# Moving routing work in the last attention step and the first expert pair in a fused attention and mixture-of-experts kernel

### Which function is being tuned?

```python
def reference(x, ctx, mask, ...):
    x = x + attention(layernorm(x), ctx, ctx, mask, wq, bq, wk, bk, wv, bv, wo, bo)
    h = layernorm(x)
    shared = (silu(h @ shared_gate) * (h @ shared_up)) @ shared_down
    probs = softmax(h @ router)
    top_probs, top_idx = top_k(probs, 2)
    coef = sum(one_hot(top_idx, 8) * top_probs[..., None], axis=2)
    routed = sum_e coef[:, e] * ((silu(h @ gate[e]) * (h @ up[e])) @ down[e])
    return x + routed + shared
```

### Which lines change?

In the last attention step, the choice of the second expert ends at block 6, and rank matmuls, their copy, the counts and the slot starts follow at blocks 8 and 9. The slot sums (`located`) come after the third tile's heads and the positions after the fourth's. The split of the first two shared weights goes to ScalarE after the tenth block and to VectorE among the heads, from GpSimd. The statistics of group 6 follow the positions, and GpSimd computes their norm before its first scatter. In the feed-forward part, the weight splits lie two per unit in units 1 to 3 and none in unit 5. The high and low part of pair 0 are formed within unit 5; unit 5's down products come after pair 0's gate and up, and the ranks, counts and starts of chunk 1 one pair later. One more tile is combined in the last unit instead of after it.

```diff
-        MEASURED_AT = {(2, 4): 0, (3, 4): 1, (4, 4): 2, (5, 4): 3, (6, 4): 4, (6, 7): 5, (7, 8): 6}
-        SUMMED_AT = {(2, 7): 0, (3, 7): 1, (4, 7): 2, (5, 7): 3, (6, 5): 4, (6, 8): 5, (7, 9): 6}
+        MEASURED_AT = {(2, 4): 0, (3, 4): 1, (4, 4): 2, (5, 4): 3, (6, 4): 4, (6, 7): 5}
+        SUMMED_AT = {(2, 7): 0, (3, 7): 1, (4, 7): 2, (5, 7): 3, (6, 5): 4, (6, 8): 5}
         NORM_AT = {2: (0,), 3: (1,), 4: (2,), 5: (3,), 6: (4, 5)}
-        ROWS_AT = {(3, 0): 0, (4, 0): 1, (5, 0): 2, (6, 0): 3, (7, 0): 4, (7, 4): 5}
+        ROWS_AT = {(3, 0): 0, (4, 0): 1, (5, 0): 2, (6, 0): 3, (7, 0): 4, (7, 2): 5}
         TURN_AT = {(3, 4): 0, (4, 4): 1, (5, 4): 2, (6, 4): 3, (7, 3): 4, (7, 7): 5}
         COPY_AT = {(3, 5): 0, (4, 5): 1, (5, 5): 2, (6, 5): 3, (7, 4): 4, (7, 8): 5}
-        LOGITS_AT = {(3, 7): 0, (4, 7): 1, (5, 7): 2, (6, 7): 3, (7, 6): 4, (7, 9): 5}
-        TAKEN_AT = {(3, 8): 0, (4, 8): 1, (5, 8): 2, (6, 8): 3, (7, 6): 4, (7, 9): 5}
-        FIRST_AT, SECOND_AT, PLACED_AT, RANKS_AT = (7, 0), (7, 1), (7, 3), (7, 4)
-        STARTED_AT, LOCATED_AT, POSITIONS_AT = (7, 5), (7, 6), (7, 7)
-        SPLIT_AT = {(7, 2): 0, (7, 3): 1}
+        LOGITS_AT = {(3, 7): 0, (4, 7): 1, (5, 7): 2, (6, 7): 3, (7, 5): 4, (7, 9): 5}
+        TAKEN_AT = {(3, 8): 0, (4, 8): 1, (5, 8): 2, (6, 8): 3, (7, 5): 4, (7, 9): 5}
+        FIRST_AT, SECOND_AT, CHOSEN_AT, PLACED_AT, RANKS_AT, STARTED_AT = (7, 0), (7, 1), (7, 6), (7, 8), (7, 9), (7, 9)
+        NSPLIT = 2
...
-            return (0, 2, 4) if g == NG - 1 else (1, 4, 7)
+            return (0, 3, 6) if g == NG - 1 else (1, 4, 7)
...
                     routing.norm(pool, g)
-            for n in SPLIT_AT.values():
-                weights_low(pool, both, n, both.w_low_ready)
...
                             routing.rows_copied(act, COPY_AT[g, j], k, ps_t[k])
-                    if (g, j) in SPLIT_AT:
-                        act.wait_ge(mt_filled, NG)
-                        act.wait_ge(xb_ready, NT)
-                        weights_high(nc, act, both, SPLIT_AT[g, j])
                 if g == 3:
...
                 if g == NG - 1:
+                    act.wait_ge(mt_filled, NG)
+                    act.wait_ge(xb_ready, NT)
+                    for n in range(NSPLIT):
+                        weights_high(nc, act, both, n)
                     routing.exps(act, 0)
...
                         routing.second(dve, 0)
+                    if (g, j) == CHOSEN_AT:
                         routing.chosen_both(dve, 0)
...
                         routing.started(dve, 0)
-                    if (g, j) == LOCATED_AT:
-                        routing.located(dve, 0)
-                    if (g, j) == POSITIONS_AT:
-                        routing.positions(dve, 0)
                     if (g, j) in MEASURED_AT:
...
                         rows_low(min(g + 2, NG), t)
+                    if g == NG - 1 and t == 0:
+                        weights_low(dve, both, 0, both.w_low_ready)
+                    if g == NG - 1 and t == 2:
+                        routing.located(dve, 0)
+                if g == NG - 1:
+                    weights_low(dve, both, 1, both.w_low_ready)
+                    routing.positions(dve, 0)
+                    dve.wait_ge(x1_ready, TG * (NG - 1))
+                    routing.measured(dve, 6)
+                    routing.summed(dve, 6)
                 if project_next:
...
                     values(g, t)
-                    if t == TG - 1 and scores_next:
+                    if t == (TG - 1 if rows_next else 1) and scores_next:
                         if rows_next:
...
         COMBINED_IN_PAIR = {PAIRS[0] + 4 + t: t for t in range(TILES[0])}
-        SHARE = (0, 0, 1, 2, 2, 2, 1, 2, 2, 1)
+        SHARE = (0, 0, 1, 2, 2, 2, 1, 2, 2, 2)
         COMBINED_IN_UNIT = {BEFORE + i: list(range(TILES[0] + sum(SHARE[:i]), TILES[0] + sum(SHARE[:i + 1])))
...
         TAKEN_AT = {2: 6, 4: 7}
-        SPLIT_AT = ((2,), (3,), (4, 5), (6, 7), (8,), (9,))
+        SPLIT_AT = ((2,), (3, 4), (5, 6), (7, 8), (9,), ())
         FIRST_AT, SECOND_AT = 4, 5
...
         def gpsimd(pool):
+            routing.norm(pool, 6)
             for t in range(NT):
                 routing.scatter(pool, xs, t)
-                if t == 2:
-                    routing.norm(pool, 6)
                 if t == 8:
...
+            def pair_high(i):
+                act.wait_ge(e_xt_filled, i + 1)
+                if i >= 2:
+                    act.wait_ge(e_gu_filled, i - 1)
+                copy(xt_hi[:, i % 2, 0:live(i)], ps_r[i % 2][:, 0:live(i)]).then_inc(e_xhi_ready, 1)
+
             def unit(n):
...
                 silu(n)
+                if n == BEFORE - 1:
+                    pair_high(0)
                 if (n, 2) in TURN_AT:
...
-            def pair_high(i):
-                act.wait_ge(e_xt_filled, i + 1)
-                if i >= 2:
-                    act.wait_ge(e_gu_filled, i - 1)
-                copy(xt_hi[:, i % 2, 0:live(i)], ps_r[i % 2][:, 0:live(i)]).then_inc(e_xhi_ready, 1)
-
             def pair_silu(i):
...
-            pair_high(0)
             for i in range(NPAIR + 2):
...
+            def pair_low(i):
+                dve.wait_ge(e_xhi_ready, i + 1)
+                v_.tensor_tensor(flat(xt_lo[:, i % 2, 0:live(i)]), flat(ps_r[i % 2][:, 0:live(i)]),
+                                 f32(flat(xt_hi[:, i % 2, 0:live(i)])), ALU.subtract).then_inc(e_xlo_ready, 1)
+
             def unit(n, first):
...
                 hidden(n)
-                if n == SECOND_AT:
-                    routing.chosen_both(dve, 1)
+                if n == BEFORE - 1:
+                    pair_low(0)
                 if m == 0 and g + 1 < NG:
...
                 hidden_low(n)
+                if n == SECOND_AT:
+                    routing.chosen_both(dve, 1)
                 if m == 0 and not first:
...
-            def pair_low(i):
-                dve.wait_ge(e_xhi_ready, i + 1)
-                v_.tensor_tensor(flat(xt_lo[:, i % 2, 0:live(i)]), flat(ps_r[i % 2][:, 0:live(i)]),
-                                 f32(flat(xt_hi[:, i % 2, 0:live(i)])), ALU.subtract).then_inc(e_xlo_ready, 1)
-
             def pair_hidden(i):
...
-            pair_low(0)
             for i in range(NPAIR + 2):
...
                     pair_hidden_low(i - 1)
-                if i == 0:
+                if i == 1:
                     routing.ranked(dve, 1, ps_u[1][:, 2 * P:])
                     routing.counted(dve, 1)
-                if i == 1:
+                if i == 2:
                     routing.started(dve, 1)
-                if i == 2:
                     routing.located(dve, 1)
...
             units(3, BEFORE, 2)
-            down(BEFORE - 1)
-
             experts, packed = {}, [None]
...
                 else:
-                    pe.wait_ge(h_ready, BEFORE)
+                    pe.wait_ge(h_ready, BEFORE - 1 + i)
                 for t in range(live(i)):
...
                     pe.wait_ge(e_hlo_ready, i - 1)
+                if i == 1:
+                    pe.wait_ge(routing.ranks_taken, 2)
                 for t in range(live(i)):
...
                 if i == 0:
+                    down(BEFORE - 1)
+                if i == 1:
                     routing.placed(pe, 1, ps_u[1][:, 2 * P:])
...
                     pair_hidden_transposed(i - 1)
```

### What does the profiler show before the change?

The page is one execution under the profiler, slowest core; times in us unless marked ns, Lnnn a source line. Parts: engine busy times, 40 slices in busy tenths (PEclk is TensorE's granted clock), DMA queues, the critical chain, the costliest instruction groups (busy, mean ns, idle before and its releaser), DMA issues.

```text
span 507.6 us, 11736 instructions
## 1 busy us (share of the span) xinstructions
PE 445.2 (88%) x4092; PEld 380.4 (75%) x4092; DVE 374.4 (74%) x943; ACT 275.8 (54%) x571; POOL 227.2 (45%) x267
## 2 busy tenths in 40 slices
PE   4977897989999999999669889689997998999993
PEld 2654875758687787877558778589997998888883
DVE  4779797888887887878675467876653577756887
ACT  4457384562766748474754465446564665554330
POOL 4726333235341422412147747006772377507771
PEclk9988998979999999999987999799998999999999
DMA  8465123153254635554221235227895698855543
GB/s 259 140 227 154 41 70 71 39 176 128 68 179 152 185 125 150 143 151 115 63 63 74 105 106 197 94 65 253 282 285 186 188 287 265 254 189 169 179 150 119
DMA packets 60975, 77.99 MB, mean 154 GB/s; under 512 B 14349, under 2 KB 42998, under 8 KB 60918
## 3 DMA queue, kind: packets, MB, share of 16 engines
q1 hardware_dynamic: 54773, 60.45, 38.9%
q0 software_dynamic: 6144, 16.79, 10.4%
HBM read 30.70 MB, written 33.92 MB: 127 GB/s over the span
## 4 chain that ended last, share of the span: by engine, by line
PE 48%; DVE 17%; ACT 11%; issue 9%; POOL 6%; DMA 5%; SPq 1%; ACTq 0%; DVEq 0%
PE ps_q L1433 11%; POOL rows_by_slot L301 6%; PE ps_q L1318 5%; PE ps_g L2161 5%; DMA region<-rows_by_slot 4%; PE ps_g L2059 3%; DVE p_lo L766 3%; DVE mx L1161 3%; PE ps_u L2059 3%; PE ps_y L2095 3%; ACT pf L1035 3%; PE ps_y L2186 2%; PE ps_r L2144 2%; ACT p_hi L1029 2%; PE ps_sc L1408 1%
## 5 line engine op out<-in xcount | busy, mean ns | idle before, releaser
L766 POOL TENSOR_TENSOR p_lo<-pf,p_hi 128x512 bf16<-128x512 f32 (+1 forms) x24 | 27.9, 1163 | 95.3 <-ACT pf L1035 95.3
L1029 ACT ACTIVATE p_hi<-ps_sc 128x512 f16<-128x512 f32 (+1 forms) x80 | 48.9, 612 | 37.6 <-PE ps_sc L1411 28.7
L2161 PE MATMUL ps_g<-wt,xt_hi 128*128 x312 | 66.2, 295 | 1.8 <-issue 0.9
L1161 DVE TENSOR_REDUCE mx<-ps_mx 128x6 f32<-128x462 f32 (+1 forms) x96 | 53.4, 578 | 10.9 <-PE ps_mx L1380 10.9
L766 DVE TENSOR_TENSOR p_lo<-pf,p_hi 128x512 bf16<-128x512 f32 (+1 forms) x56 | 42.5, 760 | 15.9 <-ACT pf L1035 15.4
L2161 PEld LDWEIGHTS ps_g<-wt,xt_hi 128*128 128x128 f32 x312 | 51.6, 192 | 2.3 <-issue 2.3
L1035 ACT ACTIVATE pf<-ps_sc 128x512 f32<-128x512 f32 (+1 forms) x80 | 49.3, 616 | 0.0
L1380 PE MATMUL ps_mx<-kmax,q_hi 128*128 128x308 f32 (+2 forms) x128 | 49.1, 444 | 0.0
L2161 PE MATMUL ps_g<-wt,xt_lo 128*128 x156 | 44.3, 284 | 0.0
L1961 DVE TENSOR_TENSOR xt_lo<-ps_r,xt_hi 128x512 fp32r<-128x512 f32 (+1 forms) x40 | 27.1, 677 | 22.7 <-ACT xt_hi L1756 22.4
L1745 POOL DMA_INDIRECT raw<-outs_by_slot,region x32 | 30.6, 955 | 28.8 <-DMA outs_by_slot<-yp 16.4
(11 more groups left out here) (235 smaller groups left out, 1431.2 us busy)
## 6 DMA issues: line engine op xcount, KB each, us to landing
rows_by_slot<-raw SPq DMA_DIRECT2D x8, 1280.0 KB, 5.3
region<-rows_by_slot SPq DMA_DIRECT2D x38, 256.0 KB, 3.4
outs_by_slot<-yp SPq DMA_DIRECT2D x38, 256.0 KB, 3.4
qpair<-q_hi SPq DMA_DIRECT2D x128, 64.0 KB, 2.0
x_res<-x_d SPq DMA_DIRECT2D x8, 512.0 KB, 6.0
qpair<-q_lo SPq DMA_DIRECT2D x64, 64.0 KB, 2.0
out_d<-x_res SPq DMA_DIRECT2D x7, 512.0 KB, 3.5
raw<-eg_d SPq DMA_DIRECT2D x8, 128.0 KB, 2.1
```

Source lines behind the costliest of these rows:

```text
L766: engine.tensor_tensor(p_lo[0:rows, j], pf[0:rows, j % NPF], p_hi[0:rows, j], ALU.subtract).then_inc(done, 1)
L1029: nc.scalar.activation(p_hi[0:rows, j], ps_sc[j % 2][0:rows], ACT.Exp)
L1161: v_.tensor_reduce(mx[:, i, h0:h1], ps_mx[n % 2][:, 0:(h1 - h0) * KEYS].rearrange("p (h k) -> p h k", k=KEYS), AX.X, ALU.max).then_inc(mx_ ...
L2161: last = mm_(ps_g[b][:, t * 2 * DE:(t + 1) * 2 * DE], x[:, b, t, k], wt[:, bass.ds(e, 1), w + k].rearrange("p o d -> p (o d)"), start=(j = ...
```

### How long did it take before?

| | before |
|---|---|
| median of 3 runs | 510.78 us (509.62 to 510.87) |
| profiled execution | 509.39 us, span 507.6 us |
| PE busy | 445.2 us (88%) |
| DVE busy | 374.4 us (74%) |
| ACT busy | 275.8 us (54%) |
| POOL busy | 227.2 us (45%) |
| the chain that ended last | PE 48%, DVE 17%, ACT 11%, issue 9%, POOL 6%, DMA 5% |

### What was expected?

Bounds: TensorE waiting behind VectorE's routing in the last attention step, then expert pairs waiting for GpSimd's scatters. Delays of 0.6 + 3 us passing nearly whole gave 510.8 + 3.5 = 514.3 us, range 510.0 to 518.0.

### Did it help?

The kernel now needs 1.6% more time.

The changed kernel took 519.89 us (median of 4 runs, 516.56 to 528.25) against 510.25 us (median of 4 runs of the kernel before); the ratio is 1.0165, with a 95% interval of 1.0116 to 1.0213. That is 8.4 us slower by the ratio, where 3.5 us were forecast. Runs disturbed by a lower clock, here the one of 528.25 us, are in the medians and ranges but outside every ratio.

The account below looks back on a forecast made before the run.

Parts of the forecast that it names:

- The last step gains 4.5 of 6 us: Last attention step: routing spread over later blocks takes back 4.5 of 6 us; values begin about 268.4, not 272.9 us.
- The first scatter comes 15.6 us after the values begin: Chunk 0's scatter, formerly at 267.45 us, follows values, splits, positions and group 6's norm; it starts at 284.0 us.
- Pair 0 is ready at 330.1 us, and the whole gain ahead of it is spent on waiting for rows: Expert pair 0 waits for chunk 0's scattered rows until 330.1 us, 0.6 us later than the 329.5 us before.
- The block puts chunk 1's positions 3 us later in relation to pair 0: Between pairs 0 and 1, unit 5's down products, VectorE's additions and later ranks and counts delay chunk 1's positions 3 us.
- The delay of chunk 1's scatter passes to the end nearly whole: Chunk 1's 32 scatters to the end: their 0.6 + 3 us delay passes through nearly whole, giving 514.3 us.
- The strongest way to a faster kernel is a last step without waits: Last step loses all waits, positions some 7 us sooner, pair 0 at 323 us: 507.5 us; chance of faster 0.14.

### Why was the prediction wrong?

The direction was right and the size was not: 514.3 us were forecast with a range up to 518.0, and the kernel took 519.9 us. The loss was forecast as 3.5 us and came out as 8.4 us by the ratio. That late rows would eat the gain and that the block around pair 0 would cost time was rightly seen; a stall ahead of both was not.

The main cause: the change starts the scatter of chunk 0 only after the heads of the last attention step, at 285.27 instead of 267.45 us, and two things that cost little or even gained with early rows became expensive. First, GpSimd computes the norm of group 7 after the ninth scattered tile. Its input was ready at 296.0 us, the norm began at 308.28 us, ScalarE waited 13.0 us for it (2.4 us before), and the shared units stood still. With this norm after the fifth tile the changed kernel took 514.95 instead of 519.9 us (5.0 us less by the ratios to the kernel before). That such a delay alone costs this much is shown from the other side: with this norm alone moved behind all of chunk 0's scatters, the kernel before took 524.35 instead of 510.9 us. Second, the high and low part of pair 0 now stand inside unit 5, ahead of unit 5's own low part on VectorE, and unit 5's down products stand behind pair 0's gates on TensorE, so unit 5 waits with pair 0 for the rows. With the earlier norm TensorE waited 10.60 us for them, and 4.50 us once this block was put back as it was as well; that kernel took 509.3 us, ratio 0.9976 to the kernel before. The two together make up the loss: 5.0 and 4.6 us by the ratios, against 8.4 us lost and 1.2 us that the last kernel lies below the kernel before. The feed-forward part alone, with early rows, took 506.8 us; with late rows added it took 519.5 us. Which part of the block costs most stays open.

- "The last step gains 4.5 of 6 us." Not shown wrong. Counted from VectorE's last work on the score maxima (237.58 us before, 238.22 after) to the first value products (272.73 and 270.04 us), the step took 35.2 us before and 31.8 us after, a gain of 3.3 us in this pair of profiles. In the three other kernels with the changed step it took 30.2 to 31.3 us. In the kernel before with a late norm and in the one with the feed-forward part alone, where the step is the old one, it took 38.5 and 37.6 us, and the logits in it ran 3.58 instead of 1.95 us at a granted clock of 0.50. Some 1.4 us of each gain come from scores that are asked for sooner, which the forecast did not name.
- "The first scatter comes 15.6 us after the values begin." Held: 285.27 - 270.0 = 15.3 us.
- "Pair 0 is ready at 330.1 us, and the whole gain ahead of it is spent on waiting for rows." This is the step that failed. It took the scatter as the only thing that starts pair 0 and supposed that the shared units are done by then. Behind the norm's wait they were not: pair 0 began at 335.92 us, released by VectorE's low part of the shared units' rows and not by its own rows. Chunk 0's last scatter ended at 327.8 us. In the four kernels in which TensorE waited for rows, pair 0 began 4.2 us after the end of this scatter, so the rows were there at about 332.0 us, by estimate. That is 1.9 us later than forecast and 2.5 us later than pair 0 began before the change (329.48 us); the stall added the other 3.9 us. The forecast counted the norm as 1.4 us of work among the scatters and did not ask who waits for it. A queue that starts 18 us later delays everything in it, not only its last entry. With the norm moved, pair 0 did wait for rows, as the step has it. That it began at 330.90 us, close to the forecast, is in part luck: in that profile the first scatter stood at 282.99 us, 1.0 us ahead of the forecast, and the rows took 47.9 instead of 46.1 us from there.
- "The block puts chunk 1's positions 3 us later in relation to pair 0." The mechanism was right, the size too small: the way from pair 0's transposes to chunk 1's first scatter grew from 14.9 to 20.6 us. 3.3 us of these 5.7 are the block itself, as the feed-forward part alone shows (18.2 us), in which TensorE ran at full clock. The other 2.4 us are mostly the clock: pair 0's gates and unit 5's down products took 5.3 us after the change, at a granted clock of 0.50, and 3.0 us in the feed-forward part alone, on the same work.
- "The delay of chunk 1's scatter passes to the end nearly whole." Held, in every profile: from that scatter to the end of the span lie 163.2 us before, 163.1 after, and 160.4 to 163.2 in the six other kernels.
- "The strongest way to a faster kernel is a last step without waits." It did not come about. TensorE's two idle stretches of 2.55 and 3.43 us in the last step are gone, though others of 2.01, 1.16 and 1.07 us have come, and the first scatter came 1.3 us later than forecast and not 7 us sooner, and pair 0 began at 335.92 us instead of 323. The faster kernel (506.8 us) was the one that left attention as it was and kept the rows early.

On the order of work the traces agree with the Trainium skill, page "PSUM — Partial Sum Buffer", section "Engine vs sequencer instructions": ScalarE, VectorE and GpSimd work strictly first in, first out. The norm's place behind nine tiles, with ScalarE idle for 13.0 us, is such a case.

The granted clock was 0.55 between 310 and 322 us, after TensorE had been busy for 3.6 of 13 us; the same stretch before the change had 1.00. The page "TensorE: Matmul & The Clock Gate" of the Trainium skill, section "What's actually happening", says that an idle array is held at 1.2 GHz and sustained work releases it to 2.4 GHz; this trace agrees.

### What carries over to other kernels?

When a long run of queued instructions starts later, list everything that stands between its entries, and who waits for each: here a two-instruction norm among 32 scatters, moved up by four tiles, gave back 5.0 us of a loss of 8.4. Pulling a stage's first step into the stage before pays only if its data is there by then: the feed-forward part gained 3.8 us with early rows, and its block around pair 0 cost 4.6 us with late ones, so two changes should be timed alone and together. To find where time was lost, look for a row after which all profiles run alike (here the first scatter of chunk 1, 160 to 163 us before the end) and account only for what lies ahead of it. And look for the last row that the edit cannot have touched: in one of these pairs of profiles, from kernels alike up to that row, the first product of the shared units stood at 285.13 and 280.26 us before the edit began to act.

### What did the runs show of the hardware that was not expected?

Here a stall was paid twice. After TensorE's wait of 11.63 us, the logits of one group took 3.58 us (in the kernel before 1.95 us), because the clock had fallen. Pair 0's gates with unit 5's down products took 5.3 us at a granted clock of 0.50, against 3.0 us at 1.00 in the kernel with the feed-forward part alone; TensorE had been busy for only 1.06 of the 3.40 us before them. And 10 us taken off ScalarE's wait gave 5 us of time, since TensorE then stood 10.60 us for rows.
